# Decoder layer with self-attention: projecting heads in pairs, with the doubled halves filled by transfers

## What was changed

Two chunks (an even one and an odd one) are projected as one job with 128 different columns of weights, so eight jobs on steps 4, 6, ..., 18 take the place of sixteen on steps 3 to 18. The even chunk lies in the lower, the odd chunk in the upper half of the partitions. ScalarE evacuates each half on its own, and VectorE takes the low parts one step later, writing the low keys into the opposite half and the low queries into the lower half. SyncE fills the missing halves by transfers within SBUF: `double_queries` copies the high queries into the opposite half, and `keys_down` gathers the high keys into the second tile, in place of ScalarE's copy. Plain scores run nine steps ahead, the value jobs lie on steps 20, 24, 28 and 31, and the scratch space `wqk_lo_rest` is dropped. The weights are no longer repeated.

```diff
-LAG_ST, LAG_SM = 3, 11
+LAG_ST, LAG_SM = 3, 9
...
-JOBS = {1: ("xt", 0), 2: ("wo", 0), **{s: ("qk", s - 3) for s in range(3, 19)},
-        19: ("v", 0), 22: ("v", 1), 26: ("v", 2), 31: ("v", 3)}
+PAIRS = C // 2
+JOBS = {1: ("xt", 0), 2: ("wo", 0), **{4 + 2 * i: ("qk", i) for i in range(PAIRS)},
+        20: ("v", 0), 24: ("v", 1), 28: ("v", 2), 31: ("v", 3)}
...
-WEIGHT_PIECES = [(w, slice(c, c + C // 4)) for c in range(0, C, C // 4) for w in range(2)]
+WEIGHT_PIECES = [(w, slice(c, c + PAIRS // 2)) for c in range(0, PAIRS, PAIRS // 2) for w in range(2)]
...
-         ("s", 6), ("st", 1), ("v", 2), ("s", 7), ("s", 8), ("v", 3), ("st", 2), ("s", 9), ("turn", 1), ("s", 10)]
+         ("s", 6), ("st", 1), ("v", 2), ("s", 7), ("s", 8), ("v", 3), ("st", 2), ("turn", 1)]
...
+            def flat_half(g, w, h, rows):
+                return qk[g // HG % 2][rows, w, g % HG, h * PAIRS:(h + 1) * PAIRS, :].rearrange("p c t -> p (c t)").bitcast(F32)
+
+            def keys_down(g):
+
+                sp.wait_ge(qk_ready, (g // HG + 1) * PAIRS)
+                if g >= 2:
+                    sp.wait_ge(p_ready, (g - 1) * KB)
+                if g >= 1:
+                    sp.wait_ge(keys_ones_ready, g * 32)
+                for h, own in enumerate(halves):
+                    sp.dma_start(keys_ones[lower, g % 2, h * HALF:(h + 1) * HALF].bitcast(F32), flat_half(g, 1, h, own))\
+                      .then_inc(keys_ones_ready, 16)
+
+            def double_queries(g):
+
+                sp.wait_ge(qk_ready, (g // HG + 1) * PAIRS)
+                if g >= 1:
+                    sp.wait_ge(q_doubled, g * 32)
+                for h, own in enumerate(halves):
+                    sp.dma_start(flat_half(g, 0, h, halves[1 - h]), flat_half(g, 0, h, own)).then_inc(q_doubled, 16)
+
+            sp.wait_ge(ones_ready, 4)
+            for g in range(4):
+                double_queries(g)
+            for g in range(PARTS * HG):
+                keys_down(g)
+                ahead = g - g % HG + 2 * ((g + 2) % HG) + (HG if g % HG >= HG - 2 else 0)
+                if (g + 2) % HG < HG // 2:
+                    for q in (ahead, ahead + 1):
+                        if 4 <= q < PARTS * HG:
+                            double_queries(q)
...
-                    act.activation(qk[slot][:, :, :, i, :], bank.rearrange("p (w g t) -> p w g t", w=2, g=HG),
-                                   ACT.Copy).then_inc(hi_ready, 1)
+                    made = bank.rearrange("p (w g t) -> p w g t", w=2, g=HG)
+                    for h, own in enumerate(halves):
+                        last = act.activation(qk[slot][own, :, :, h * PAIRS + i, :], made[own], ACT.Copy)
+                    last.then_inc(hi_ready, 1)
...
-                    if k % KB == 1 and (has_next or k + 2 * KB < STEPS):
-                        ahead = k // KB + 2
-                        high_keys(part * HG + ahead, ahead, part + ahead // HG, slot)
...
-                    dve.wait_ge(hi_ready, (part + 1) * C + i + 1)
-                    dve.tensor_tensor(q_lo[slot][DH:P, :, i, :], half[DH:P, 0], qk[slot][DH:P, 0, :, i, :].bitcast(F32),
-                                      ALU.subtract)
-                    k_lo = qk[slot][DH:P, 1, :, i, :]
-                    dve.tensor_tensor(k_lo, half[DH:P, 1], k_lo.bitcast(F32), ALU.subtract).then_inc(qk_ready, 1)
+                    dve.wait_ge(hi_ready, (part + 1) * PAIRS + i + 1)
+                    for h, own in enumerate(halves):
+                        at = h * PAIRS + i
+                        q_hi, k_hi = (qk[slot][own, w, :, at, :].bitcast(F32) for w in range(2))
+                        dve.tensor_tensor(q_lo[slot][lower, :, at, :], half[own, 0], q_hi, ALU.subtract)
+                        last = dve.tensor_tensor(qk[slot][halves[1 - h], 1, :, at, :], half[own, 1], k_hi, ALU.subtract)
+                    last.then_inc(qk_ready, 1)
...
-                    if k in jobs and jobs[k][0] != "v":
+                    if k in jobs and jobs[k][0] in ("xt", "wo"):
                         rest(jobs[k], 1 - slot, part)
+                    if k - 1 in jobs and jobs[k - 1][0] == "qk":
+                        rest(jobs[k - 1], 1 - slot, part)
...
                 wait_for(pe, max_ready, m - 1)
+                if b == 0:
+                    pe.wait_ge(q_doubled, (m + KB) * (32 // KB))
...
-                    pe.wait_ge(keys_ones_ready, part * HG + k // KB + 1)
+                    pe.wait_ge(keys_ones_ready, (part * HG + k // KB + 1) * 32)
```

More of the change, by code:

```diff
@@ L186, in self_attention @@
     ident = t["ident"]
-    w_raw = attn[:].rearrange("p a b -> p (a b)").rearrange("p (w c d) -> p w c d", w=2, c=C)
+    w_raw = attn[:].rearrange("p a b -> p (a b)").rearrange("p (w c d) -> p w c d", w=2, c=PAIRS)
+    lower, upper = slice(0, DH), slice(DH, P)
+    halves = (lower, upper)
     sc = psum("scores", [P, 2, POS], F32)
@@ L205, in self_attention @@
     max_turned, max_rows_ready = sem("max_turned"), sem("max_rows_ready")
-    keys_ones_ready = sem("keys_ones_ready")
+    keys_ones_ready, q_doubled = sem("keys_ones_ready"), sem("q_doubled")
     st_full, p_ready = sem("st_full"), sem("p_ready")
@@ L218, in freed @@
         if kind == "qk":
-            return qk_ready, (part + 1) * C + i + 1
+            return qk_ready, (part + 1) * PAIRS + i + 1
         if kind == "v":
@@ L229, in bank_of @@
         return pj[:, ORDER.index(job) % 2, :]
-    def twice(a):
-        return a.rearrange("p c (o d) -> p c o d", o=1).broadcast_to([P, C // 4, 2, DH])
     def weights_low(eng, pieces):
@@ L238, in weights_low @@
             eng.wait_ge(w_hi_ready, n + 1)
-            eng.tensor_tensor(w_lo[:, w, cs], twice(w_raw[:, w, cs]), w_hi[:, w, cs].bitcast(F32), ALU.subtract)\
+            eng.tensor_tensor(w_lo[:, w, cs], w_raw[:, w, cs], w_hi[:, w, cs].bitcast(F32), ALU.subtract)\
                .then_inc(w_ready if n < 2 else w_rest_ready, 1)
@@ L310, in _ @@
             for w, cs in WEIGHT_PIECES:
-                act.activation(w_hi[:, w, cs], twice(w_raw[:, w, cs]), ACT.Copy).then_inc(w_hi_ready, 1)
+                act.activation(w_hi[:, w, cs], w_raw[:, w, cs], ACT.Copy).then_inc(w_hi_ready, 1)
             def evacuate(job, slot, part):
@@ L349, in max_row @@
                 act.wait_ge(max_turned, g + 1)
-                row = q_lo[slot if gl < HG else 1 - slot][0:1, gl % HG].rearrange("p c t -> p (c t)")
+                row = q_lo[slot if gl < HG else 1 - slot][DH:DH + 1, gl % HG].rearrange("p c t -> p (c t)")
                 act.activation(row, ov[0:1, (gl + 1) % 2, :], ACT.Copy).then_inc(max_rows_ready, 1)
[L353 to L359, removed]
             def first(job):
@@ L369, in _ @@
             act.wait_ge(ones_ready, 4)
-            for g in range(2):
-                high_keys(g, g, 0, 0)
             for kind, i in START:
@@ L504, in project @@
                         pe.wait_ge(w_ready, 2)
-                    elif i % 4 == 0 and isinstance(part, int) and part < 0:
-                        pe.wait_ge(w_rest_ready, i // 2)
+                    elif i == PAIRS // 2 and isinstance(part, int) and part < 0:
+                        pe.wait_ge(w_rest_ready, 2)
                     for w in range(2):
                         out = bank[:, w * PT:(w + 1) * PT]
-                        hi = w_hi[:, w, i].rearrange("p o d -> p (o d)")
-                        lo = w_lo[:, w, i].rearrange("p o d -> p (o d)")
+                        hi, lo = w_hi[:, w, i], w_lo[:, w, i]
                         pe.matmul(out, hi, xT_hi[:], start=True, stop=False)
@@ L544, in turn_maxima @@
                 for b in range(KB):
-                    last = pe.matmul(ov[0:DH, (gl + 1) % 2, b * P:(b + 1) * P],
+                    last = pe.matmul(ov[lower, (gl + 1) % 2, b * P:(b + 1) * P],
                                      neg_max[:, gl % 4, b:b + 1].broadcast_to([P, DH]), ident_r[:], start=True, stop=True)
@@ L592, in steps @@
                         if ahead == STEPS:
-                            pe.wait_ge(qk_ready, (part + 2) * C)
+                            pe.wait_ge(qk_ready, (part + 2) * PAIRS)
                         scores(part * STEPS + ahead, ahead, slot if ahead < STEPS else 1 - slot)
@@ L612, in _ @@
                     project(job, 0, (qk_ready, job[1] - 3) if job[0] == "qk" else None, -1)
-            pe.wait_ge(qk_ready, C)
+            pe.wait_ge(qk_ready, PAIRS)
             pe.wait_ge(ones_ready, 4)
@@ L1365, in build @@
         t["early_loaded"] = all_.enter_context(nc.semaphore("early_loaded"))
-        with nc.sbuf_tensor("wqk_hi", [P, 2, C, 2, DH], F32R) as weights:
+        with nc.sbuf_tensor("wqk_hi", [P, 2, PAIRS, P], F32R) as weights:
             t["wqk_hi"] = weights
         t["early"] = all_.enter_context(nc.sbuf_tensor("early", [P, 2 * 2 * C * DH], F32))
-        with nc.sbuf_tensor("wqk_lo", [P, 2, C, 2, DH], F32R) as weights:
+        with nc.sbuf_tensor("wqk_lo", [P, 2, PAIRS, P], F32R) as weights:
             t["wqk_lo"] = weights
```

(7 more changed lines are left out.)

## What the kernel has to compute

```python
xq = einsum('bsh,oh->bso', x, wq)      # the same for xk, xv; x is layer-normalized
xq = xq.reshape(4, 16, 512, 64)        # a plain reshape: a "head" is 32 tokens x 16 chunks
scores = softmax(einsum('bhid,bhjd->bhij', xq, xk) * 64 ** -0.5)
out = einsum('bhij,bhjd->bhid', scores, xv).reshape(4, 512, 1024)
x = x + einsum('bso,ho->bsh', out, wo)
# then a cross-attention to 77 keys and a mixture of 8 experts with a shared one
```

## Where the time went without the edit

| | before |
|---|---|
| median of 3 runs | 918.53 us (918.06 to 919.76) |
| profiled execution: its own time | 925.08 us |
| profiled execution: span of the trace | 923.3 us |
| TensorE matmuls busy | 862.1 us (93%), 5460 instructions |
| VectorE busy | 599.8 us (65%), 1388 instructions |
| ScalarE busy | 447.0 us (48%), 803 instructions |
| GpSimd busy | 365.5 us (40%), 303 instructions |
| mean granted clock of TensorE | 0.955 of full speed |
| plain and transposed scores, values: matmuls (L537, L578, L582, L558) | 256, 256, 256, 1024 |
| projection matmuls into `projected` (L511 to L513) | 720 |

### One profiled run, no edit

How to read it: one execution, slowest core, us unless ns; L and a number is a source line. 1 busy time by engine, 2 the same in 40 slices (tenths; PEclk the granted TensorE clock), 3 DMA queues, 4 the chain that set the end, 5 groups by cost and what they waited for, 6 DMA issues and landing times. The chain is left out here.

```text
span 923.3 us, 16502 instructions
## 1 busy us (share of the span) xinstructions
PE 862.1 (93%) x5460; PEld 620.1 (67%) x5460; DVE 599.8 (65%) x1388; ACT 447.0 (48%) x803; POOL 365.5 (40%) x303
## 2 busy tenths in 40 slices
PE   3999999999899999899999998699999479999998
PEld 3676676676576676576676665567666368888887
DVE  4777677587477677567677585745886575555554
ACT  3765565465355555456555564335455452323222
POOL 7154444444344444444444465527676240000000
PEclk9999999999899999899999999569999669999999
DMA  4000000000000000000000100900000000000000
GB/s 140 1 2 1 2 1 1 2 1 1 3 2 1 2 1 1 3 2 1 2 1 1 41 1 13 252 1 1 1 0 1 1 0 1 12 0 11 0 11 11
DMA packets 17719, 12.17 MB, mean 13 GB/s; under 512 B 9440, under 2 KB 16864, under 8 KB 17520
## 3 DMA queue, kind: packets, MB, share of 16 engines
q1 hardware_dynamic: 17648, 11.24, 4.3%
HBM read 10.19 MB, written 1.05 MB: 12 GB/s over the span
## 5 line engine op out<-in xcount | busy, mean ns | idle before, releaser
L289 POOL TENSOR_TENSOR p_sum<-p_sum,probs 128x512 f32<-128x512 f32 x128 | 163.4, 1276 | 167.1 <-ACT probs L330 164.7
L402 DVE TENSOR_REDUCE neg_max<-scores 128x1 fp32r<-128x512 f32 x256 | 175.2, 686 | 68.9 <-PE scores L537 65.8
L330 ACT ACTIVATE probs<-scoresT 128x512 f32<-128x512 f32 x256 | 150.5, 589 | 55.0 <-PE scoresT L582 49.5
L558 PE MATMUL out_and_sum<-probs,vals_self 128*64 128x256 f32 x1024 | 140.3, 396 | 0.0
L286 POOL TENSOR_TENSOR p_sum<-probs 128x512 f32<-128x512 f32 x64 | 81.9, 1280 | 128.8 <-ACT probs L330 128.8
L319 ACT ACTIVATE qk<-projected 128x512 fp32r<-128x512 f32 x120 | 71.0, 592 | 98.9 <-PE projected L513 98.1
L578 PE MATMUL scoresT<-qk 128*128 128x512 f32 x256 | 110.9, 433 | 6.1 <-issue 6.1
L558 PEld LDWEIGHTS out_and_sum<-probs,vals_self 128*64 128x64 f32 x1024 | 62.8, 137 | 65.2 <-issue 34.6
L582 PE MATMUL scoresT<-q_lo,keys_ones 128*128 128x512 f32 x256 | 103.8, 405 | 0.7
L537 PE MATMUL scores<-qk 128*128 128x512 f32 x256 | 102.1, 400 | 2.1 <-DVE qk L417 1.5
L1213 ACT ACTIVATE gate<-g 128x512 f32<-128x512 f32 x72 | 42.9, 597 | 118.1 <-PE u L1334 118.0
(11 more groups left out here) (204 smaller groups left out, 1603.2 us busy)
## 6 DMA issues: line engine op xcount, KB each, us to landing
ctx_rep<-in_ctxT SPq DMA_DIRECT2D x4, 616.0 KB, 7.7
up<-in_up SPq DMA_DIRECT2D x2, 1024.0 KB, 6.8
x_res<-in_x SPq DMA_DIRECT2D x4, 256.0 KB, 3.5
down<-in_down SPq DMA_DIRECT2D x1, 1024.0 KB, 8.9
out<-x_res SPq DMA_DIRECT2D x4, 256.0 KB, 2.3
attn<-in_wqT SPq DMA_DIRECT2D x1, 512.0 KB, 4.9
attn<-in_wkT SPq DMA_DIRECT2D x1, 512.0 KB, 6.9
wvT<-in_wvT SPq DMA_DIRECT2D x1, 512.0 KB, 7.0
```

Source lines behind the costliest of these rows:

```text
L289: pool.tensor_tensor(total, total, probs[:, ml % PB, :], ALU.add)\
L330: act.activation(probs[:, ml % PB, :], st[:, ml % 2, :], ACT.Exp, scale=DH ** -0.5).then_inc(p_ready, 1)
L402: dve.tensor_reduce(neg_max[:, ml // KB % 4, ml % KB:ml % KB + 1], sc[:, ml % 2, :], AX.X, ALU.max, negate=True).then_inc(max_ready, 1)
L558: pe.matmul(ov[DH * odd:DH * odd + DH, gl % 2, 0:HALF], vals[:, gl, b, :], probs[:, (gl * KB + b) % PB, HALF * odd:HALF * odd + HALF], sta ...
```

## Expected

The prediction took TensorE to set the pace of the self-attention: 918.5 us, less 39 for halved projection, plus 7 given back for VectorE and 2 at the start, made 888 us, between 876 and 904.

## Timing with the edit

The edit saved 3.5% of the run time.

The changed kernel takes 886.88 us against 919.14 us beside it, a ratio of 0.9645 (95% interval 0.9609 to 0.968): 32 us faster. Measured a second time, the ratio was 0.964 (0.9615 to 0.9666). The profiled execution took 889.24 us, with a span of 887.5 us.

A forecast was written before the change was run, and what follows sets the result against it.

The forecast's parts named there:

- 8 jobs of 0.70 us in 7 parts: Self-attention loop: sixteen jobs a part become eight, so TensorE loses 5.6 us in each of seven parts, 39 us.
- ScalarE's work hardly matters: Other engines' work hardly falls: ScalarE loses the key copies but evacuates each job in two halves; no time was set.
- the transfers are hidden in the loop: Transfers mostly hidden: a store of four times as much lands in 2.3 us, and each has three or more steps.
- feared stall at the seam of two parts: Low parts, doubling and first score stall TensorE in every part and drop its clock: 46 us; chance of slower 0.07.
- 926 us: Whole kernel, if TensorE stalls between parts: 918.5 - 39 + 46; the strongest way to a slower kernel.
- The stretch with granted clock 0.95: Stretch before the change that priced the stall: 2.9 us less busy and 5% of 74 us, 6.6 us, in seven parts.
- 7 us back for VectorE: Steps with projections: bunched subtractions and scores only nine steps ahead hold TensorE up, 1 us given back per part.
- The estimate of 6.97 us: VectorE's busy time in four steps with projections, from 11.98/15 of 8.72 us; 95% of TensorE's 7.32 us.
- the start, put at 2 us: Ahead of the loop: transfers against scores, values and less splitting and projecting, a net of 2 us more.
- five transfers in a row: At the start: four doublings, then the first keys, ahead of the first transposed scores, 11.5 us.
- the credit: At the start: less splitting of weights and projecting, set against the transfers within the net of 2 us more.

## Review

### Why the prediction was right

The main cause of the 32 us (886.88 us against 919.14 us): TensorE set the pace of the self-attention, and the change takes half of the projection matmuls out of its queue, 48 of 0.12 us in each of seven parts. With the matmuls put back in the loop and everything else left as changed, the kernel took 928.38 us, 1.0066 of the time before the change, against 0.9645 without them. The difference of 0.042 is 39 us, and the prediction's 8 jobs of 0.70 us in 7 parts made 39 us. In the traces an undisturbed part fell from 67.47 to 61.73 us, and returned to 67.48 us with the matmuls put back.

That ScalarE's work hardly matters was right: with the key copies put back on it, 6.16 us more in a part, the part took 61.65 us. That the transfers are hidden in the loop was right too: for the keys by the same run, as the part is as short with their transfers, 61.73 us, and for keys and queries together by the run with the matmuls put back, whose part of 67.48 us is that of the kernel before, which has no such transfers. The feared stall at the seam of two parts, from the last low parts through the doubling to the first score, did not come: behind the start the only wait for a doubled query is one of 0.3 us, of a weight load, and the time stayed far from 926 us. The stretch with granted clock 0.95, from which the prediction priced that stall, holds a pause of 3 us that the changed kernel has as well.

Two terms had the wrong size, and that they partly cancelled is luck. The prediction gave 7 us back for VectorE, 1 us a part, at an estimated 95% of its time in the steps with projections. VectorE is in fact fuller than that. With two thirds of the remaining projection matmuls left out, four steps still took 7.22 us, and TensorE waited for maxima: this is VectorE's own pace, 99% of the 7.32 us that TensorE needs. The estimate of 6.97 us came from the mean of a wider stretch; in the four steps themselves VectorE had been busy for 7.17 us before the change. Yet nothing was given back: 7.22 is still under 7.32, and from 60 to 490 us TensorE's matmuls show no wait for a maximum, so scores nine steps ahead were early enough. It helps that VectorE takes the low parts one step later and so finds ScalarE's result ready. With the low parts taken in the step of their job the part took 62.74 us, 1.0 us more. That is the size which the prediction gave back, but it belongs to a kernel without this part of the change.

The other term is the start, put at 2 us and measured at 5.5 us: the product that needs the first transferred keys was issued at 42.89 us instead of 37.34 us. The prediction set 11.5 us for five transfers in a row against 5 us of scores and values, and so counted on some 4.5 us from less splitting and projecting ahead of the loop. The transfers came as priced: four doublings took from 31.18 to 40.09 us, 2.2 us each, and the product with the keys came 11.7 us after the first issue. What it had wrong is the credit. VectorE's subtractions end the projection ahead of the loop, at 31.1 us after and 31.75 us before, so halving TensorE's matmuls there gained 0.65 us.

The run with the key copies put back on ScalarE shows how the 5.5 us divide, as it has the doublings but no transfer of keys. The first scores wait for the first doubling, which costs 2.75 us: they start 2.80 us after the subtractions end, against 0.05 us before. TensorE has had nothing to do from 25.5 us on by then, and its granted clock is 0.50, the level of 1.2 GHz, until about 39 us. From the first scores to the product with the keys the same 43 matmuls take 7.43 us without transfers of keys, against 5.54 us before at a clock of 1.00; these 1.9 us are put down to the clock, as no wait for a transfer shows among them. With the keys transferred they take 8.99 us, another 1.55 us. The sum is 2.75 + 1.9 + 1.55 - 0.65 = 5.55 us, from single executions. It also says why bringing the first keys forward gained nothing: their product came at 39.47 us, but the second head's keys then kept TensorE waiting for 2.6 us, its clock fell again to 0.50, and the kernel took 888.84 us.

A transfer of 64 KB within SBUF landed 2.0 us after its issue. The Trainium skill, page "DMA: Bandwidth & Descriptors", section "Anatomy of one DMA — SWDGE (gpsimd) path", gives about 2.0 us of fixed cost and the bytes over 436 GB/s, for transfers that GpSimd issues; an estimate by it for 64 KB is 2.15 us. The traces agree within 0.15 us, for transfers that SyncE issues.

At the start the granted clock was 0.50 from 30 to 39 us, after TensorE had been idle from 25.5 us, and 1.00 again from 40 us. The Trainium skill, page "TensorE: Matmul & The Clock Gate", section "What's actually happening", says that an idle array runs at 1.2 GHz and that activity releases the clock to 2.4 GHz; the trace agrees.

The sum: 39 us expected in the loop and 39 us shown by the matmuls put back; 7 us given back expected and none seen; 2 us lost at the start expected and 5.5 us seen. The 39 us carry the forecast, and they were right for the reason given. That 888 us met 886.88 us to within 2 us is in part luck, as the two misses go opposite ways.

### What to carry to other kernels

Where one engine is busy all the time in a stretch, the starts of its own instructions price what is taken off it, and the gain holds until the next engine's work for the same steps is as long. Measure that second pace by emptying the first engine's queue: here 7.22 us beside 7.32 us, so fewer matmuls alone would have brought little more in these steps. If only a busy share is at hand, take it from exactly the steps in question (7.17 us here), not from a wider stretch (6.97 us). Transfers that replace copies can hide in a loop with several steps of lead, as here (61.73 us a part with the keys transferred, 61.65 us with them copied), but ahead of the loop each one in a chain is paid, and the pause can lower the clock for the work behind it, here to 0.50 for some 9 us. Before crediting the start with less work on one engine, look which engine ends it: here VectorE, so halving TensorE's work there gained 0.65 us.

### What the runs showed of the hardware

A subtraction of 64 partitions by 256 took 0.42 us, no less than one of 128 partitions by 256 (0.42 us, the low part of x), so this work costs twice when it is cut into halves of the partitions. ScalarE's evacuation took 592 ns on average for 128 partitions by 512 before and the same 592 ns for 64 partitions by 512 after. And 128 transfers of keys and 128 of queries, 16.8 MB in all, nearly all of them beside the matmuls of the loop, cost nothing there that an undisturbed part's length shows: 61.73 us with the keys transferred against 61.65 us with them copied, and, with as many matmuls as before, 67.48 us with all these transfers against 67.47 us without any.
